# Softmax row sums folded to 64 rows with a DMA between, six V blocks open at the start, and rotary halves swapped by DMA

### What is the reference?

```python
x = L0_attn_x                       # (8, 2048, 4096) f32
xn = layernorm(x)
# attention: 32 query heads, 8 key/value heads, head size 128
q, k, v = xn @ Wq.T, xn @ Wk.T, xn @ Wv.T
q = q * cos + rotate_half(q) * sin  # rotate_half: (x1, x2) -> (-x2, x1)
k = k * cos + rotate_half(k) * sin
attn = softmax(causal(q @ k.T / sqrt(128)))
s = (attn @ v) @ Wo.T
# eight low-rank experts (r = 16), weighted by a router
g = silu(2 * sum_h (8 * softmax(xn @ Wr.T + br))[h] * (xn @ A[h].T) @ B[h].T)
out = x + s * g
```

### Which lines change?

Row sums: the sum of a chunk is still folded from 1024 to 512 columns; then its lower 64 partitions are moved by DMA beside its upper 64, added to them a tile later, and the 64 rows are split into high and low halves of one tile `hl`, so that D is one product. For chunks 1 to 3 the first F tile's exponentials are added to those of A (B's are added after), where A was copied and B added before. Rotary: the swapped halves are written by two DMAs into `evs`, and one multiplication with the sine replaces two of 64 rows. Start: Wv's eight pieces are loaded between the x blocks and cast on GpSimd, and the V products of the first six blocks are interleaved by Wv piece, in six PSUM banks.

```diff
+NVB = 6
+WV_BEFORE = [0, 0, 2, 4, 6, 7, 8] + [8] * (TBL - 6)
@@ sync
+            def swap(u):
+                sp.wait_ge(pj_ev, u + 1)
+                if ROPED[u] > 1:
+                    sp.wait_ge(rope_d, ROPED[u] - 1)
+                sp.dma_start(out=evs[0:64, :], in_=ev[u % 2][64:128, :]).then_inc(sw_ld, 16)
+                sp.dma_start(out=evs[64:128, :], in_=ev[u % 2][0:64, :]).then_inc(sw_ld, 16)
...
+            for tb in range(TBL):
+                for qq in range(4):
+                    load_x(4 * tb + qq)
+                for i in range(WV_BEFORE[tb], WV_BEFORE[tb + 1]):
+                    load_wv(i)
...
+                if n in LAST_OF:
+                    ck = LAST_OF[n]
+                    sp.wait_ge(cb_d, ck + 1)
+                    sp.dma_start(out=sacc[ck % 2][0:64, 512:1024], in_=sacc[ck % 2][64:128, 0:512]).then_inc(mv_s, 16)
+                if n >= 2 and n - 2 in U_AT:
+                    swap(U_AT[n - 2])
@@ tensor
+            def v_piece(tb, i):
+                u = U_V0 + tb
+                if i % 2 == 0:
+                    pe.wait_ge(tr_ev, 4 * tb + i // 2 + 1)
+                pe.wait_ge(wv_c, i + 1)
+                for c in range(4 * i, 4 * i + 4):
+                    mm = pe.matmul(vbank(u), bigb(tb, c), wv[:, c * 512:(c + 1) * 512],
+                                   start=(c == 0), stop=(c == NEC - 1))
...
+            for tb in range(1, NVB):
+                for qq in range(4):
+                    transposes(tb, qq)
+                    if qq:
+                        for i in range(2 * qq - 2, min(2 * qq, WV_BEFORE[max(tb, 2)])):
+                            v_piece(tb, i)
...
-                    pe.matmul(S[n % 2][:, 0:512], ones[:], hi[:, :], start=True, stop=False)
-                    pe.matmul(S[n % 2][:, 0:512], ones[:], lo[:, :], start=False, stop=True
-                              ).then_inc(sc_mm)
+                    pe.matmul(S[n % 2][:, 0:512], ones[:], hl[:, :], start=True, stop=True).then_inc(sc_mm)
@@ vector
-                v.tensor_tensor(t12[0:64, :], src[64:128, :], sinb[64:128, cs], ALU.mult)
-                v.tensor_tensor(t12[64:128, :], src[0:64, :], sinb[0:64, cs], ALU.mult)
-                v.tensor_tensor(dst[:, cs], src[:, :], cosb[:, cs], ALU.mult).then_inc(rope_m)
+                v.tensor_tensor(dst[:, cs], ev[u % 2][:, :], cosb[:, cs], ALU.mult)
+                v.wait_ge(sw_ld, 32 * ROPED[u])
+                v.tensor_tensor(evs[:, :], evs[:, :], sinb[:, cs], ALU.mult).then_inc(rope_m)
...
-                    if kd == "A":
+                    if kd == "A" and tq == 0:
...
+                    elif kd == "F" and f == 0:
+                        pa, pb = pT[(PR[n] - 2) % 4], pT[(PR[n] - 1) % 4]
...
+                        v.tensor_tensor(sa[:, :], pa[:, :], p[:, :], ALU.add).then_inc(sum_d)
+                        v.wait_ge(sum_d, PR[n] - 1)
+                        v.tensor_tensor(sa[:, 256:512], sa[:, 256:512], pb[:, 256:512], ALU.add)
+                        v.tensor_tensor(sa[:, 896:1024], sa[:, 896:1024], pb[:, 512:640], ALU.add).then_inc(sum_d, 2)
...
                     if n in LAST_OF:
                         v.wait_ge(sum_d, PR[n] + 1)
                         v.tensor_tensor(sa[:, 0:512], sa[:, 0:512], sa[:, 512:1024], ALU.add).then_inc(cb_d)
-                        v.wait_ge(cb_d, ck + 1)
-                        if ck:
-                            v.wait_ge(sc_mm, D_AT[ck - 1] + 1)
-                            v.wait_ge(hl_d, ck)
-                        v.tensor_copy(hi[:, :], sa[:, 0:512]).then_inc(h_d)
-                        v.wait_ge(h_d, ck + 1)
-                        v.tensor_tensor(lo[:, :], sa[:, 0:512], hi[:, :], ALU.subtract).then_inc(hl_d)
+                if n and n - 1 in LAST_OF:
+                    ck = LAST_OF[n - 1]
+                    sa = sacc[ck % 2]
+                    v.wait_ge(mv_s, 16 * (ck + 1))
+                    v.tensor_tensor(sa[0:64, 0:512], sa[0:64, 0:512], sa[0:64, 512:1024], ALU.add).then_inc(fd_d)
+                    v.wait_ge(fd_d, ck + 1)
+                    if ck:
+                        v.wait_ge(sc_mm, D_AT[ck - 1] + 1)
+                        v.wait_ge(hl_d, ck)
+                    v.tensor_copy(hl[0:64, :], sa[0:64, 0:512]).then_inc(h_d)
+                    v.wait_ge(h_d, ck + 1)
+                    v.tensor_tensor(hl[64:128, :], sa[0:64, 0:512], hl[0:64, :], ALU.subtract).then_inc(hl_d)
@@ gpsimd
+            for i in range(8):
+                g_.wait_ge(wv_ld[i], 16)
+                g_.tensor_copy(wv[:, i * 2048:(i + 1) * 2048], wvst[:, i * 2048:(i + 1) * 2048]).then_inc(wv_c)
```

More of the change, by code:

```diff
@@ L265, in build_nc @@
         sacc = [at("sacc0", R + 49664, 1024, F32), at("sacc1", ST + 4096, 1024, F32)]
-        hi = at("hi", R + 53760, 512, BF16)
-        lo = at("lo", R + 54784, 512, BF16)
+        hl = at("hl", R + 53760, 512, BF16)
         rd = at("rd", R + 55808, 512, F32)
         ev = [at("ev%d" % i, R + 57856 + 1024 * i, 512, BF16) for i in range(2)]
-        t12 = at("t12", R + 68608, 512, BF16)
+        evs = at("evs", R + 68608, 512, BF16)
         ctst = [at("ctst%d" % i, R + 69632 + 1024 * i, 512, BF16) for i in range(2)]
@@ L300, in sbank, with vbank @@
             return S[k // 2][:, (k % 2) * 512:(k % 2) * 512 + 512]
+        def vbank(u):
+            return sbank(u - 2) if 2 <= u < NVB else P[u % 2][:, :]
         def obank(u):
@@ L319, in build_nc @@
         v_ld = [sem("v_ld0"), sem("v_ld1")]
+        sw_ld = sem("sw_ld")
         rope_m, rope_d = sem("rope_m"), sem("rope_d")
@@ L328, in build_nc @@
         sum_d, cb_d, h_d, hl_d = sem("sum_d"), sem("cb_d"), sem("h_d"), sem("hl_d")
+        mv_s, fd_d = sem("mv_s"), sem("fd_d")
         rd_d, cx_d = sem("rd_d"), sem("cx_d")
@@ L405, in _, with load_wv @@
             sp.dma_start(out=brr[:, :], in_=brh[:, :]).then_inc(c_ld, 16)
-            for xq in range(NXS):
-                load_x(xq)
-            for i in range(8):
+            def load_wv(i):
                 sp.dma_start(out=wvst[:, i * 2048:(i + 1) * 2048],
                              in_=wv4[0, :, i * 2048:(i + 1) * 2048]).then_inc(wv_ld[i], 16)
-            for xq in range(NXS, 4 * TBL):
-                load_x(xq)
+            for tb in range(TBL):
[3 more added lines that the diff above has]
+                    load_wv(i)
             sp.wait_ge(nv, 3 * 14 + 2)
@@ L422, in _ @@
             load_piece(N_A)
+            for u in range(U_Q1, U_Q1 + N_DENSE):
+                swap(u)
             sp.wait_ge(lt_ev, TBL)
@@ L508, in transposes @@
                 mm.then_inc(tr_mm)
+            def v_piece(tb, i):
[6 more added lines that the diff above has]
+                                   start=(c == 0), stop=(c == NEC - 1))
+                if i == 7:
+                    mm.then_inc(pj_mm)
             def v_part(u, qq):
                 _, half, tb = UNITS[u]
-                if qq == 0 and u >= 2:
-                    pe.wait_ge(pj_ev, u - 1)
+                if qq == 0:
+                    pe.wait_ge(pj_ev, u - NVB + 1 if u < NVB + 2 else u - 1)
                 for c in range(8 * qq, 8 * qq + 8):
-                    if half == 0 and tb == 0 and c % 4 == 0:
-                        pe.wait_ge(wv_c, c // 4 + 1)
                     if half == 1 and tb == 0 and c % 2 == 0:
@@ L539, in _ @@
             pe.wait_ge(c_cast, 2)
-            for tb in range(TBL + 1):
-                for qq in range(4):
-                    if tb:
+            for qq in range(4):
+                transposes(0, qq)
+            for i in range(WV_BEFORE[2]):
+                v_piece(0, i)
+            for tb in range(1, NVB):
+                for qq in range(4):
+                    transposes(tb, qq)
+                    if qq:
+                        for i in range(2 * qq - 2, min(2 * qq, WV_BEFORE[max(tb, 2)])):
+                            v_piece(tb, i)
+                for i in range(6, WV_BEFORE[tb]):
+                    v_piece(tb, i)
+                if tb > 1:
+                    for i in range(WV_BEFORE[tb], min(7, WV_BEFORE[tb + 1])):
+                        for t in range(tb + 1):
+                            v_piece(t, i)
+            for tb in range(NVB, TBL + 1):
+                for qq in range(4):
+                    if tb > NVB:
                         pe.wait_ge(tr_ev, 4 * (tb - 1) + qq + 1)
@@ L546, in _ @@
                         transposes(tb, qq)
+                    if tb == NVB:
+                        for t in ((0, 1), (2, 3), (4,), (5,))[qq]:
+                            v_piece(t, 7)
             for u in range(U_K0, U_V1):
@@ L717, in rope @@
                 dst = (kb if kind == "k" else qb)[n % 2]
-                src = ev[u % 2]
                 cs = slice(tc * 512, (tc + 1) * 512)
                 v.wait_ge(pj_ev, u + 1)
-                if ROPED[u] > 1:
-                    v.wait_ge(rope_d, ROPED[u] - 1)
-                v.tensor_tensor(t12[0:64, :], src[64:128, :], sinb[64:128, cs], ALU.mult)
```

(44 more changed lines are left out.)

### Where does the old version spend its time?

One profiled execution on the slowest core, in us unless ns is written; L12 is line 12 of the kernel. 1 busy time (PEld: TensorE's weight loads), 2 busy tenths in 40 slices (PEclk: granted clock), 3 DMA queues, 4 the chain that ended last, 5 costly groups with the idle time before them and its releaser, 6 DMA issues.

```text
span 2918.0 us, 45225 instructions; the slowest of 8 cores (2910.6 to 2918.0 us)
## 1 busy us (share of the span) xinstructions
PE 2826.9 (97%) x13951; PEld 1340.7 (46%) x14224; DVE 1663.9 (57%) x2636; ACT 1056.8 (36%) x1378; POOL 648.9 (22%) x546
## 2 busy tenths in 40 slices
PE   4999999999999999999999999998999999999999
PEld 2554554444444444444444444443444444444444
DVE  6853068788688698797787886895111111111111
ACT  2730145455455465454554554554000000000000
POOL 0000022222222222223223223222222222222221
PEclk9999999999999999999999999999999999999999
DMA  9975112222221221222122122248666665566652
GB/s 269 260 201 152 33 43 68 63 57 75 62 68 57 64 71 62 65 63 68 62 64 67 60 71 62 71 150 247 157 146 148 150 145 148 150 148 150 149 145 80
DMA packets 132616, 318.92 MB, mean 109 GB/s; under 512 B 29856, under 2 KB 45600, under 8 KB 131360
## 3 DMA queue, kind: packets, MB, share of 16 engines
q1 hardware_dynamic: 112032, 296.08, 37.2%
q10 hardware_dynamic: 20352, 19.93, 2.3%
HBM read 261.95 MB, written 54.00 MB: 108 GB/s over the span
## 4 chain that ended last, share of the span: by engine, by line
PE 90%; DVE 5%; issue 2%; DMA 1%; ACT 1%; SPq 0%; DVEq 0%; ACTq 0%; POOLq 0%; POOL 0%; another core or an unknown queue 0%
PE P L533 34%; PE S L595 20%; PE P L595 10%; PE P L520 8%; PE S L619 7%; PE C L648 7%; DVE sacc L844 2%; DMA wvst<-wv 1%; PE S L610 1%; PE S L568 1%; PE S L611 1%; ACT pT L976 1%; PE C L506 1%; PE C L665 1%; DVE lo L855 1%
## 5 line engine op out<-in xcount | busy, mean ns | idle before, releaser
L533 PE MATMUL P<-big,wb 128*128 128x512 bf16 x4993 | 1309.2, 379 | 6.2
L976 ACT ACTIVATE pT<-S,sml 128x1024 bf16<-128x1024 f32 (+2 forms) x640 | 630.9, 986 | 565.0 <-PE S L619 544.2
L533 PEld LDWEIGHTS P<-big,wb 128*128 128x128 bf16 x5120 | 490.7, 98 | 535.7 <-issue 1.2
L595 PE MATMUL S<-big,wb 128*128 128x512 bf16 x2636 | 593.7, 379 | 2.7
L844 DVE TENSOR_TENSOR sacc<-sacc,pT 128x1024 f32<-128x1024 f32 x384 | 491.2, 1279 | 149.5 <-ACT pT L976 135.0
L1027 POOL TENSOR_TENSOR pT<-pT,cm 128x256 bf16<-128x256 bf16 x256 | 211.7, 829 | 960.6 <-ACT pT L976 960.5
L595 PEld LDWEIGHTS S<-big,wb 128*128 128x128 bf16 x2688 | 262.9, 98 | 317.2 <-issue 0.3
L1000 ACT ACTIVATE gs<-C 128x512 f32<-128x512 f32 x128 | 76.3, 597 | 818.7 <-PE C L665 799.1
L1018 POOL CAST wb<-st 128x1024 bf16<-128x1024 f32 x156 | 242.7, 1556 | 578.5 <-ACT pT L976 449.0
L1035 POOL TENSOR_TENSOR ob<-ob,xr 128x512 f32<-128x512 f32 x128 | 191.3, 1495 | 721.0 <-DVE ob L867 696.5
L648 PE MATMUL C<-pT,vb 128*128 128x512 bf16 (+3 forms) x1263 | 337.0, 348 | 5.1 <-ACT pT L976 2.1
(11 more groups left out here) (62 smaller groups left out, 1662.4 us busy)
## 6 DMA issues: line engine op xcount, KB each, us to landing
st<-wq SPq DMA_DIRECT2D x128, 512.0 KB, 4.1
st<-wo SPq DMA_DIRECT2D x128, 512.0 KB, 6.1
xs<-x_tok SPq DMA_DIRECT2D x64, 512.0 KB, 7.5
xr<-xT SPq DMA_DIRECT2D x128, 256.0 KB, 5.0
outT<-ob SPq DMA_DIRECT2D x128, 256.0 KB, 2.8
st<-wk SPq DMA_DIRECT2D x32, 512.0 KB, 4.1
ctxs<-ctst SPq DMA_DIRECT2D x120, 128.0 KB, 1.8
big<-ctxs ACTq DMA_DIRECT2D x24, 640.0 KB, 6.3
```

The costliest lines, as they stand in the source:

```text
L533: mm = pe.matmul(P[u % 2][:, :], wb[i % 2][:, c * 128:(c + 1) * 128], bigc(tc, c), start=(c == 0), stop=(c == NEC - 1))
L595: mm = pe.matmul(obank(u), wb[SIDX[("o", eb)] % 2][:, c * 128:(c + 1) * 128], bigc(tc, c), start=(c == 0), stop=(c == NEC - 1))
L976: a.activation(pT[PR[n] % 4][:, e0:e1], S[n % 2][:, e0:e1], AF.Exp, bias=sml[:, C_SH:C_SH + 1], scale=ISQ).then_inc(act_d)
```

### What were the times without the change?

| | before |
|---|---|
| median of three runs | 2919.09 us |
| profiled execution: its own time / span of the slowest core | 2919.52 us / 2918.0 us |
| TensorE busy | 2826.9 us, 97% |
| VectorE busy | 1663.9 us, 57% |
| ScalarE busy | 1056.8 us, 36% |
| GpSimd busy | 648.9 us, 22% |
| chain that ended last | TensorE 90%, VectorE 5%, issue 2%, DMA 1%, ScalarE 1% |
| mean DMA rate | 109 GB/s |

### Did it help?

Change in run time: +11.3%.

The changed kernel takes 11% more time: the ratio to the kernel before is 1.1132, with a 95% interval of 1.1116 to 1.1147, against 2918.34 us (median of 7).

What follows compares the result with a forecast made beforehand. The prediction took TensorE to bound the kernel and summed 2919 - 28 (products) - 15 (start) - 22 (old waits) + 125 (new waits) = 2979 us; it predicted 2975 us, range 2885 to 3035.

Steps and rivals of the forecast that it cites:

- 28 us fewer products: Ones-products in the attention: one fewer per chunk, 0.22 us apart, 128 chunks, takes 28 us off a busy TensorE.
- 15 us from the start: Start, transposes waiting 37.7 us for normalised x: six open V blocks let work run during Wv loading, saving an estimated 15.
- 22 us of old waits gone: Attention: TensorE's existing idle time at the ones-products, 22.4 us, was subtracted as 22 us.
- 125 us of new waits at the ones-products: Attention: the longer way from last scores to ones-product adds 5 us a head in 25 heads with at most four units.
- 1.2 us for the two middle chunks: Ones-products of a head's two middle chunks: TensorE was expected to wait about 1.2 us for lo.
- none for the first: Ones-product of a head's first chunk: no wait expected, because one tile more lies between.
- 2.6 us for the last: Ones-product of a head's last chunk: 2.6 us wait, as it comes three tiles later instead of four (5.4 us by proportion).
- 0.5 to 1 us off for a VectorE with less to do: Row sums on VectorE: its lighter load may win back 0.5 to 1 us of lo's 2 us lateness.
- The half microsecond to spare: Before the ones-product in the old kernel's rows: lo ended at 1234.94, 0.5 us before it was needed.
- 1.8 for the move: DMA of 128 KB between fold and second fold: 1.8 us to landing, taken from a store of that size.
- 0.7 for the second fold: Second fold after the DMA move, before the ones-product: at least 0.7 us added.
- The heads with eight units have room: Attention: the seven heads with eight units between were expected to absorb the longer way, adding no waits.

### Why was the prediction wrong?

The forecast was 2975 us (2885 to 3035), slower by 2%: 28 us fewer products, 15 us from the start, 22 us of old waits gone, and 125 us of new waits at the ones-products. The time is about 3249 us. The direction and the place were right, the size was not.

**The main cause.** The row sums of a chunk (a quarter of a head) now go through a DMA and a second fold before the ones-product (the product with ones that adds them over the partitions), and TensorE, which issues in order, stands still for it: 214.8 us in 83 waits on one core, where there were 20.0 us before. Behind 48 of these 83 waits TensorE also runs for a while at 1.2 instead of 2.4 GHz: after one of 2.85 us the next 3.4 us had 0.54 of the clock. With the row sums alone put back the kernel took 2911 us; with the folded sums alone in the kernel before it took 3223 us.

**The step that failed first: the price of a wait.** The sum counted a wait at its own length and put the clock behind it at nothing. On core 1 TensorE's busy time in the attention grew by 66 us, although it had 28 us of products less. With products that nobody reads put in the place of the waits the granted clock rose from 0.967 to 0.993 on core 1, and the kernel became 88 us faster by its slowest core (51 us by the median of cores 0 to 3), while doing 195 us more of work. So the term "5 us a head, 125 us" lacked some 93 us of half clock. The kernel before gave no sign of it: its waits there, 22 of 1.0 us in the mean, go with a mean granted clock of 0.998.

**The step that failed second: the size of the waits.** Forecast were 1.2 us for the two middle chunks, none for the first, 2.6 us for the last. On core 1 the 22 plain heads with four units (a unit is 32 products of the next head's projections) show 2.46 and 2.07 us for the middle ones, 0 for the first and 2.79 us for the last: 7.3 us a head, 161 us for the 22. The last chunk came out near, by some luck: the prediction's own figures (1.2 us, plus 7.2 less 5.4 us of work between) make 3.0 and not 2.6. The middle ones were not right, because I took 0.5 to 1 us off for a VectorE with less to do. VectorE did have less to do (1561.7 for 1663.9 us), but it stood before the second fold and waited for the move, 306.2 us in all: time saved ahead of a DMA that comes last could not shorten the way. The half microsecond to spare was that of one place, too: in heads with four units it was 1.1 and 1.3 us in the median at the middle chunks (core 1 before), and from the end of the fold to the end of the split the way grew there by some 3.3 us in the median, more than the added 2.5 us (1.8 for the move, 0.7 for the second fold). Also the move costs 2.35 us from fold to fold in the timeline, where I had 1.8, the landing of a store of the same size. With the move made by a VectorE copy the kernel took 2967 us, and the waits fell to 54 us. (The Trainium skill, "DMA: Bandwidth & Descriptors", section "Anatomy of one DMA — SWDGE (gpsimd) path", has about 2.0 us fixed for a DMA of another path plus its bytes; by it 128 KB would take 2.3 us, an estimate; the 2.2 us to landing and the 2.35 us agree, and the last heads below do not.)

**The last heads.** I had counted the two heads at the end as any other. Seven ones-products there (all but those of the first chunks) waited 38 us together on core 1, 4.9 to 6.4 us in the mean by place in the head, and the granted clock was 0.82 from 2158 to 2283 us. The last head has no projection work between the chunks, but the head before it has four units as most do; there the move itself was late. The moves' time to landing on core 1, first from 2044 to 2158 us and then from 2158 to 2283 us, with the context loads that run beside the second:

```profile
sacc<-sacc SPq DMA_DIRECT2D x8, 128.0 KB, 2.3
...
sacc<-sacc SPq DMA_DIRECT2D x8, 128.0 KB, 4.3
big<-ctxs ACTq DMA_DIRECT2D x24, 640.0 KB, 5.5
```

One second fold there waited 6.89 us for its move. That the loads delay the moves was not tried.

**The start.** Forecast were 15 us; the attention began 1.4 us earlier. On core 1 the wait of the transposes for normalised x fell from 38.4 to 22.5 us, as forecast, but the waits for Wv pieces stayed (5.4 us before, 8.2 us after), 8.6 us of waits for transposed blocks came new, and TensorE's busy time in this stretch grew by 3 us, with a granted clock of 0.89 from 20 to 50 us. With everything but the row sums left in, the whole kernel gained 6.7 us. No run has the new start alone.

**What was right.** The heads with eight units have room: the ones-products of their own first three chunks waited 0 us. And TensorE does 128 products less, at 0.216 us each the 28 us of the forecast.

The account of core 1, taken from its rows so that it closes: 2917 - 1 (start) - 28 (products) + 195 (waits at the ones-products) + 11 (other idle time in the attention, net; the waits for a context tile, new, are 14.4 us) + 93 (clock) + 2 (output projection) = 3189 us. The forecast had 103 for the waits, old ones taken off, and nothing for the clock. The 60 us from there to the 3249 us of the slowest cores stay open.

### What carries over to other kernels?

In a stream that one engine runs in order, a change that saves that engine a product is paid for by the way to the operand: read how long that way is and how much work lies between its two ends at the tightest place, and put the DMA's time from the end of the producer to the start of the consumer into it, not its landing alone. Where TensorE is the bound, look at the granted clock behind its waits and price them at their length and half of the slow stretch: here 83 waits of 215 us cost some 93 us more. A lighter engine gained nothing here, because a DMA between its operations came last.

### What did the hardware show that was not expected?

Short waits of TensorE bring the half clock, but not each time. Three places on core 1 of the changed kernel (TensorE alone; each wait, and the 3.4 us behind it):

```profile
519.09:521.15 2.06, 0.00 (x1) 1.00 0.00 0
521.15:524.55 3.40, 3.40 (x17) 1.00 0.52 154
1118.82:1120.88 2.06, 0.00 (x1) 1.00 0.00 0
1120.88:1124.28 3.40, 3.40 (x11) 0.57 0.49 154
1172.64:1175.87 3.23, 0.00 (x1) 1.00 0.30 57
1175.87:1179.27 3.40, 3.40 (x10) 0.51 0.36 116
```

The same wait of 2.06 us was followed by the full clock at 521 us and by 0.57 at 1121 us; behind the wait of 3.23 us it was 0.51, and 10 products went through. By that the wait cost about 1.7 us more than its length (0.49 of 3.4 us), an estimate. Over the 83 waits at the ones-products of this core the clock missing in the 3.4 us behind them adds up to 70 us, somewhat less than the 93 us by which the lower clock lengthened TensorE's busy time in the attention; where the rest lies was not traced. What decides between two equal waits is not shown. In the kernel before, with waits of 0.8 us for the most part, the mean clock was 0.998.
